# A bank each for transposed queries and keys, low parts of element 0 on DVE, the second pair's roots earlier, the expert weights split later

## The diff under test

- The transposed keys (`t1_view[1]`) go to the bank `MA`, the queries stay in `MC`. DVE's copies of the keys wait for the transposes and no longer for ACT's copy of the queries; PE's `row_max(b, 0)` now waits for that copy itself. The second pair's tokens turn in `MB` in place of `MA`.
- The low parts of element 0 are computed on DVE between the first and the second `place_column` of element 3; `rank_column(3, 1)` comes after `len_step(0, 1)`.
- On ACT `len_roots(1)` comes before `queries_less_max(1, 0)` instead of after `queries_keys_values(3)`; on DVE the steps after it come before `split_max(1, 4)`.
- `high_weights` moves from after `exps(1, 0)` to after `exps(2, 4)`; `low_weights` and `bias_rows` move from element 2's row maxima to between `split_max(3, 1)` and `split_max(3, 2)`.

```diff
-        t1_view = MC.bitcast(f16)[:, 0:4 * LQ].rearrange("p (q g l) -> p q g l", q=2, g=2)
-        tokens_at = (MC, MA)
+        t1_view = tuple(v[:, 0:2 * LQ].rearrange("p (g l) -> p g l", g=2) for v in (MC.bitcast(f16), MA16))
+        tokens_at = (MC, MB)
...
# POOL
-            for b in range(B):
+            values(0)
+            for b in range(1, B):
                 low_parts(b)
                 values(b)
...
# ACT
+            len_roots(1)
             queries_less_max(1, 0)
+            queries_keys_values(3)
             exps(0, 7)
-            queries_keys_values(3)
-            len_roots(1)
 
             exps(1, 0)
-            high_weights()
             exps(1, 1)
...
             exps(2, 4)
+            high_weights()
             normed_out(1)
...
# DVE
+            def low_parts(b):
+                for n, (qk, at) in enumerate(((0, 2 * D), (1, D))):
+                    dve.wait_ge(stack_hi, 3 * b + 1)
+                    nc.vector.tensor_tensor(stack[:, b, :, qk, :, at:at + D],
+                                            qn[:, b, :, qk * C:(qk + 1) * C].rearrange("p t (h d) -> p t h d", d=D),
+                                            stack[:, b, :, qk, :, 0:D], ALU.subtract).then_inc(low0_done, 1)
...
-                dve.wait_ge(qT1_out, b + 1)
+                dve.wait_ge(t1_ready, b + 1)
...
-            rank_column(3, 1)
             len_step(0, 0)
             len_step(0, 1)
+            rank_column(3, 1)
...
             scale_heads(0)
-            for c in range(TC):
-                place_column(3, c)
+            place_column(3, 0)
+            low_parts(0)
+            place_column(3, 1)
+            place_column(3, 2)
             scale_heads(1)
...
             split_max(1, 3)
-            split_max(1, 4)
             for n in range(2, 2 + NEWTON):
                 len_step(1, n)
+            split_max(1, 4)
...
             split_max(2, 1)
-            low_weights()
...
             add_attention(0)
-            bias_rows()
...
             split_max(3, 1)
+            low_weights()
+            bias_rows()
             split_max(3, 2)
...
# PE
-                if b == 3:
+                if b >= 2:
                     pe.wait_ge(t1_out, 4)
...
-                pe.wait_ge(stack_lo, 2 * (b + 1))
+                pe.wait_ge(stack_lo, 2 * b) if b else pe.wait_ge(low0_done, 2)
                 pe.wait_ge(stack_hi, 3 * (b + 1))
+                pe.wait_ge(sel_out, 3)
+                passed(pe, qT1_out, b)
...
                 if n == 0:
+                    pe.wait_ge(qT1_out, b + 1)
                     pe.wait_ge(t1_out, 2 * b + 2)
...
-            pe.wait_ge(sel_out, 3)
-            keep_awake(6, bank=MA)
+            pe.wait_ge(sel_out, B)
+            keep_awake(6, bank=MB)
```

More of the change, by code:

```diff
@@ L246, in audio_tower @@
             th_done h_ready gelu_done y_ready y_read y_sum y_out h_copied y_last out_done half_ready
-            half_weighed c_small c_weights c_rows m2b_scaled t1_act kT_zero spare""".split()
+            half_weighed c_small c_weights c_rows m2b_scaled t1_act kT_zero low0_done spare""".split()
         S = {n: sem(n) for n in names}
@@ L257, in audio_tower @@
          gates2, th_done, h_ready, gelu_done, y_ready, y_read, y_sum, y_out, h_copied, y_last, out_done,
-         half_ready, half_weighed, c_small, c_weights, c_rows, m2b_scaled, t1_act, kT_zero, spare) = [S[n] for n in names]
+         half_ready, half_weighed, c_small, c_weights, c_rows, m2b_scaled, t1_act, kT_zero, low0_done,
+         spare) = [S[n] for n in names]
         gates = (gates0, gates1, gates2)
@@ L491, in queries_turned @@
                 act.wait_ge(t1_ready, b + 1)
-                nc.scalar.activation(qT1[:, b, :, :], t1_view[:, 0, :, :], ACT.Copy).then_inc(qT1_out, 1)
+                nc.scalar.activation(qT1[:, b, :, :], t1_view[0], ACT.Copy).then_inc(qT1_out, 1)
             def keys_turned(b):
@@ L499, in keys_turned @@
                     q = slice(QW * hh, QW * hh + QW)
-                    nc.scalar.activation(kT[q, b, :, hh, :], t1_view[q, 1, :, :], ACT.Copy).then_inc(t1_act, 1)
+                    nc.scalar.activation(kT[q, b, :, hh, :], t1_view[1][q, :, :], ACT.Copy).then_inc(t1_act, 1)
             def queries_less_max(b, g):
@@ L848, in transposed_keys @@
                 q = slice(QW * hh, QW * hh + QW)
-                nc.vector.tensor_copy(kT[q, b, :, hh, :], t1_view[q, 1, :, :]).then_inc(t1_out, 1)
+                nc.vector.tensor_copy(kT[q, b, :, hh, :], t1_view[1][q, :, :]).then_inc(t1_out, 1)
             def split_max(b, n):
@@ L1245, in transpose_heads @@
                         for half in range(2):
-                            last = nc.tensor.transpose(t1_view[:, qk, g, half * HALF:(half + 1) * HALF],
+                            last = nc.tensor.transpose(t1_view[qk][:, g, half * HALF:(half + 1) * HALF],
                                                        stack[:, b, half, qk, 4 * g:4 * g + 4, :].rearrange("p h w -> p (h w)"),
@@ L1306, in weigh @@
                     pe.wait_ge(v_done, 2 * (b + 1))
+                    pe.wait_ge(xnT_out, 2)
                     pe.wait_ge(h_done, b) if b else pe.wait_ge(rank_done, TC * B)
@@ L1548, in _ @@
             normed_outputs(b - 1)
+            pe.wait_ge(t1_out, 2 * B)
+            pe.wait_ge(t1_act, 2 * B)
             transpose_normed(0)
```

## What the kernel has to compute

```python
def reference(x, ...):                       # x: 32 x 375 x 64
    h = _L0_tok_ref(x, score_proj)           # the 187 tokens of highest score, times sigmoid(score)
    h = h + _L0_attn_ref(_layernorm(h), ...)
    h = h + _L0_ffn_ref(_layernorm(h), ...)  # 8 experts, top 2, erf GELU
    return h

# attention: 8 heads of 8 dimensions
qn = q / max(norm(q), 1e-12); kn = k / max(norm(k), 1e-12)
attn = softmax(einsum('bhld,bhmd->bhlm', qn, kn) * scale + bias[None])
out = einsum('bhlm,bhmd->bhld', attn, v) @ proj_w.T + proj_b
# experts
for e in range(E):
    y = y + (gelu(xn @ W1[e] + b1[e]) @ W2[e] + b2[e]) * w_full[..., e, None]
```

## Baseline

| | before |
| --- | --- |
| time, median of 3 | 105.53 us (105.5 to 105.59) |
| profiled execution | 105.48 us, span of its slowest core 103.8 us |
| spans of cores 0 to 7 | 103.8, 102.4, 103.0, 102.8, 102.8, 103.7, 103.1, 103.1 us |
| mean granted TensorE clock, cores 0 to 7 | 0.968, 0.995, 0.983, 0.997, 0.997, 0.967, 0.983, 0.982 |
| busy on core 0 | PE 91.4, DVE 80.0, ACT 58.7, POOL 21.6 us |
| core 0, 45 to 50 us | PE busy 2.88 of 5.00 us, granted clock 0.93 |
| core 0, 49.5 to 52 us | PE busy 2.50 of 2.50 us, granted clock 0.50 (core 5: 0.50; the six others: 1.00) |
| core 0, 54 to 66 us | PE busy 12.00 of 12.00 us, granted clock 1.00 |
| DVE, 94x128 float32 product (L866) | 0.29 us |
| last `onehot` of element 3, second `qn`, first row maximum | DVE at 23.48 to 24.62, 24.55 and 28.24 us |

### Its profile

The page is one execution under the profiler, slowest core; times in us unless marked ns, Lnnn a source line. Parts: engine busy times, 40 slices in busy tenths (PEclk is TensorE's granted clock), DMA queues, the critical chain, the costliest instruction groups (busy, mean ns, idle before and its releaser), DMA issues. The chain is left out here.

```text
span 103.8 us, 2563 instructions; the slowest of 8 cores (102.4 to 103.8 us)
## 1 busy us (share of the span) xinstructions
PE 91.4 (88%) x913; PEld 69.7 (67%) x913; DVE 80.0 (77%) x291; ACT 58.7 (57%) x157; POOL 21.6 (21%) x58
## 2 busy tenths in 40 slices
PE   1999998999789999964999999997988999999920
PEld 1684996898568685643776578645846988888820
DVE  5679989999799445663878437778687899999992
ACT  3993622544726855998166666446499556464120
POOL 6560300005040000040040000000000047668710
PEclk9999999999999999999589999999999999999985
DMA  1720546960000000000000000000000000000000
GB/s 48 120 44 2 106 74 173 222 230 24 0 3 0 0 6 0 0 3 0 0 0 6 0 0 0 6 0 0 0 6 0 3 0 9 12 16 9 12 11 16
DMA packets 4514, 3.02 MB, mean 29 GB/s; under 512 B 1251, under 2 KB 4243, under 8 KB 4501
## 3 DMA queue, kind: packets, MB, share of 16 engines
q1 hardware_dynamic: 4351, 2.81, 11.7%
q10 hardware_dynamic: 150, 0.04, 0.4%
HBM read 2.65 MB, written 0.21 MB: 28 GB/s over the span
## 5 line engine op out<-in xcount | busy, mean ns | idle before, releaser
L856 DVE TENSOR_REDUCE stack<-s 94x2 f16<-94x374 f32 x32 | 16.8, 546 | 9.0 <-PE s L1267 8.6
L512 ACT ACTIVATE P<-s 94x376 f32<-94x376 f32 (+1 forms) x32 | 15.3, 477 | 13.7 <-PE s L1295 11.9
L1291 PE MATMUL s<-bias_k,flip 96*94 96x376 f16 (+1 forms) x64 | 16.3, 336 | 0.0
L1393 PE MATMUL s<-ident 128*128 128x128 f16 (+1 forms) x178 | 14.2, 236 | 2.3 <-POOL ident L322 2.3
L372 POOL TENSOR_TENSOR yw<-yw 94x256 f32<-94x256 f32 (+2 forms) x18 | 9.1, 504 | 33.9 <-DVE yw L971 32.9
L1393 PEld LDWEIGHTS s<-ident 128*128 128x128 f16 (+1 forms) x178 | 12.5, 109 | 3.4 <-POOL ident L322 2.3
L1265 PE MATMUL s<-bias_q,flip 96*94 96x374 f16 x32 | 11.1, 346 | 2.2 <-DVE kT L849 2.1
L559 ACT ACTIVATE hT<-s,experts_p 128x188 f32<-128x188 f32 x32 | 11.1, 417 | 2.7 <-PE s L1359 2.7
L1267 PE MATMUL s<-kT,qT 128*94 128x374 f16 x32 | 10.9, 341 | 0.0
L352 POOL TENSOR_TENSOR stack<-qn,stack 94x128 f16<-94x128 f32 x8 | 3.2, 424 | 36.8 <-ACT stack L479 36.8
L1295 PE MATMUL s<-qT,kT 128*94 128x188 f16 (+1 forms) x64 | 10.6, 247 | 0.0
(11 more groups left out here) (188 smaller groups left out, 171.9 us busy)
## 6 DMA issues: line engine op xcount, KB each, us to landing
bias_k<-bias_scratch SPq DMA_DIRECT2D x2, 423.0 KB, 5.3
w1raw<-w_twice_dram SPq DMA_DIRECT2D x1, 512.0 KB
bias_q<-bias_scratch SPq DMA_DIRECT2D x1, 421.5 KB, 4.4
X<-in_x_dram SPq DMA_DIRECT2D x4, 90.0 KB, 3.4
w<-w_rows_dram SPq DMA_DIRECT2D x1, 256.0 KB, 6.8
out_dram<-yo SPq DMA_DIRECT2D x4, 23.5 KB
out_dram<-yo SPq DMA_DIRECT2D x4, 23.2 KB
w_all<-weights_dram SPq DMA_DIRECT2D x1, 65.0 KB
```

What stands on the lines that cost most here:

```text
L512: nc.scalar.activation(P[0:rows, pair, 2 * k:2 * k + 2, :].rearrange("p j l -> p (j l)"), s2[0:rows, 512 * k:512 * k + 2 * LQ], ACT.Exp, s ...
L856: nc.vector.tensor_reduce(stack[:, b, half, 0, 2 * j:2 * j + 2, 24:25], s1[0:HALF, 512 * (n % 2):512 * (n % 2) + 2 * NSEL].rearrange("p (h ...
L1291: mm(s2[0:rows, at:at + 2 * LQ].rearrange("p (h l) -> p h l", h=2), flip16[:, 0:rows], bias_k[:, part, h0:h0 + 2, shear:shear + LQ], start ...
L1393: mm(bank[:, 0:128], operand[:, :], operand[:, :], start=True, stop=True)
```

## Expected

From about 34 us on, PE was taken to set the pace. Sum: 105.5 - 2.3 (element 2's hole and its clock) + 0.3 (start) + 3.9 (weights' place) + 1.0 (new clock fall) = 108.4 us; predicted 108.2 us, range 106.5 to 109.5.

## Timing with the edit

Change in run time: +4.7%.

| | before | after |
| --- | --- | --- |
| time, median | 105.52 us (104.78 to 105.59, 4 runs) | 110.44 us (109.94 to 110.66, 4 runs) |
| ratio, 95% interval | | 1.0468 (1.0396 to 1.054) |
| spans of the 8 cores | 102.4 to 103.8 us | 106.8 to 108.5 us |
| profiled execution | 105.48 us | 110.23 us |

The change makes the kernel 4.9 us slower, 1.8 times what was forecast. Ratios leave out executions in which one die ran slower than the other; medians are over all executions, and where the text gives the times of two executions instead, these are the undisturbed ones.

What follows compares the result with a forecast made beforehand.

Steps and rivals of the forecast that it cites:

- the weights' new place: Before queries_less_max(3, 0): PE waits for high parts on ACT, low weights and bias rows on DVE, and two maxima; +3.9 us.
- the clock would fall again on some core: Behind the wait before queries_less_max(3, 0), where PE idles some 3.5 us, the clock probably falls again on some core; +1.0 us.
- the hole where element 2 enters: PE's largest hole before the experts, 2.1 us waiting for POOL's low parts and DVE's key copies, shortens by 1.3 us.
- the three reasons given: For element 2's hole: earlier roots, 1.65 us of high weights off ACT's list, keys not waiting for queries' 0.48 us copy.
- the old fall of the clock: Behind element 2's hole, cores 0 and 5 fall to 0.50 and end about 1.0 us late; saving this gives 1.0 us.
- the start: Two subtractions at 0.29 us each enter DVE's list before element 0's transposes, partly offset by no wait for queries; +0.3 us.

## Afterwards

### Why the prediction was wrong in its size

The main cause of the measured outcome is that the split of the expert weights was put between two row maxima of element 3 that PE needs at once: a delay of 3.8 us on the engine that sets the pace, and behind it 2.5 us more at half clock on the slowest core. With that split alone moved in the old kernel the time rose by 5.3%, from 105.4 to 110.8 us; with it alone put back in the new one the kernel took 104.8 us.

- That the weights' new place delays PE by 3.9 us (ACT's exponential, 1.65 us of high parts, 2.5 us on DVE, two maxima): right, 3.78 us measured between PE's transposes of the reduced queries of elements 2 and 3 (13.66 against 9.88 us). DVE waited 1.57 us for ACT and worked 2.5 us on the weights, and PE idled 3.4 us where 3.5 had been forecast. Nothing behind it caught up: from the next such transpose to the end both kernels take 33.8 us.
- That the clock would fall again on some core, for +1.0 us: this is the step that failed. The mechanism was right and its size was not. All eight cores fell, and the stretch behind the wait took 8.14 us instead of 5.63 on the slowest core, +2.5 us. With 44 products that nothing reads put in the wait, which was as long as ever, that stretch took 5.63 us again and the kernel 108.0 us. The 1.0 us had been taken from how much earlier other cores ended in the old trace. Those cores had also begun 0.4 us later: measured between the same two marks, the old fall cost 1.4 us (26.23 against 24.87 us), for 3.4 us at half clock. Here PE worked at half clock for 5.4 us. The Trainium skill, "TensorE: Matmul & The Clock Gate", section "Terms", puts the penalty at about the throttled time times the part of the clock that is taken away. Over the 5.4 us of work that makes an estimate of 2.7 us, near the 2.5 us of the trace; over all 6.8 us at half clock, the idle part included, it would make 3.4 us, and the measurement decides.
- That the hole where element 2 enters gives back 1.3 us: 0.8 us measured (24.87 to 24.03 us), mis-sized by 0.5 us. Of the three reasons given, one did most. With only the weights moved in the old kernel that stretch already took 24.08 us, because the high weights no longer stood before element 2's parts on ACT. With the weights put back and the separate banks and earlier roots kept it took 24.54 us, so these two gave 0.3 us. The keys no longer wait for the copy of the queries, but then the second row maximum waits 0.48 us for ACT's two key copies, which the old trace hid behind the first wait. The earlier roots show no gain: with the weights back, POOL's low parts are waited for 0.96 us, against 0.81 us before.
- That the old fall of the clock, on two cores, would be saved for 1.0 us: it is saved in the trace of the new kernel, where no core falls there, but it was worth only about 0.5 us of the slowest core's time. The old kernel took 105.3 to 105.6 us in executions with a core whose mean clock was 0.967 or 0.968, as on the two cores that fell in the trace, and 104.7 to 105.1 us in those with none. Without such a core another one's span of 103.0 to 103.4 us set the time, in place of 103.6 to 103.9 us. And it is not gone for good: with the start's order and the weights put back, one core of the traced execution fell there again.
- That the start costs 0.3 us: 0.1 us (10.26 against 10.15 us from the first tokens' copy to the first row maximum). The subtractions and the order of ranks cost 0.63 us, the separate banks win 0.52. With the start's order and the weights both put back the kernel took 104.1 us, 1.3% under the old one.

Sum by measured terms: 105.5 - 0.8 - 0.5 + 0.1 + 3.8 + 2.5 = 110.6 us, against 110.4 measured. With 1.0 us for the clock and the other terms as measured it would have been 109.1 us, inside the range that ended at 109.5: the clock's term alone carried the time out of it. The forecast of 108.2 us also lay 0.2 us under its own sum of 108.4, for no stated reason.

Still open: how long the clock stays down once PE works again. With DVE's part of the split late and ACT's early, so with one wait of 2.0 us in place of 0.6 and 2.8, cores of one execution lay between not falling at all (104.6 us) and 13.3 us at half clock (109.9 us). That the clock is the whole difference was shown, by 32 products that nothing reads in that wait (106.7 us instead of 111.6); what chooses between the cores was not.

### What to carry to other kernels

Work that has slack by its consumer can still be dear by its place: before moving it in an in-order list, name the instruction of the pacing engine that waits for whatever stands behind it in that list, and add to the work's own time the wait for its inputs (1.6 us here, on ACT). Price a hole on TensorE at its length plus what the clock takes behind it. Here that was 1.5 to 2.7 us from core to core behind 3.4 us of idle time, and anything from nothing to 5.3 us behind 2.0 us; products that nothing reads, put in the hole, tell the two costs apart in one run. Compare stretches from mark to mark on each core, not absolute times: within one execution the same first copy began up to 1.2 us apart on different cores.

### What the runs showed of the hardware that was not expected

- A shorter idle time cost more: PE's waits of 0.62 and 2.79 us led to half clock for 5.4 us of work on the slowest core. One wait of 1.96 us led to 13.3 us of it on one core (0.50 in every window from 66 to 78 us), to about 10 us on two, to 3.4 us on two and to none on the three others of the same execution. The kernel with the shorter wait was 1.2 us slower (111.6 against 110.4 us).
- PE was fully busy in all those windows while the clock stayed at 0.50 (4.00 of 4.00 us from 68 to 72 and from 72 to 76 us), so a busy PE did not by itself bring the clock back soon.
- The clock did not always fall while PE was idle: on two cores of the new kernel it fell 1.2 to 1.3 us after PE had work again, and on two cores of the kernel with ACT's part of the split early 1.5 us after.
